# Graph attention and expert layer: Relu of q and k twice on ScalarE, the second normalisation on GpSimd

## The edit

ScalarE reads each product of q and k from PSUM twice: once to write the rounded half, and once to write Relu back into the same PSUM bank, from which VectorE takes the rest. The full-precision copy in SBUF and VectorE's cast are gone. The transposed tokens for the router are split in hi and lo as well; the router weights stand as two halves side by side (16 columns), and the sum of both halves is taken with a matrix `fold` where the logits are transposed. The second normalisation moves from ScalarE to GpSimd, right behind its root, and two of the four tiles are scattered ahead of the root instead of three.

```diff
+                    def apply2(g, q, pair):                       # GpSimd
+                        pool.wait_ge(rstd_ready["2"], g + 1)
+                        if not early(g, 1):
+                            wait_apart(pool, scattered[q], rows_of(q, pair))
+                        for t in range(T):
+                            i = pool.tensor_scalar(rows[:, q, t, 0:D], x1[:, t, :], rstd["2"][:, t:t + 1],
+                                                   norm_bias["2"][:, t:t + 1], ALU.mult, ALU.add)
+                        i.then_inc(xn2_ready, 1)
...
+                    EARLY_TILES = T // 2
...
-                            scatter(g - 2, 1 - q, range(T - 1))
+                            scatter(g - 2, 1 - q, range(EARLY_TILES))
                         if not first:
                             root("2", g - 1, xn2_ready)
+                            apply2(g - 1, q, pair)
                         if not early(g):
-                            scatter(g - 2, 1 - q, range(T - 1, T))
+                            scatter(g - 2, 1 - q, range(EARLY_TILES, T))
...
                     def qk(g, u):                                 # ScalarE
                         act.wait_ge(qk_psum, 4 * g + u + 1)
-                        if not early(g, 1):
-                            act.wait_ge(probT_psum, 4 * g)
-                        act.activation(qk_f[:, u, :], bank[4 + u][:], ACT.Relu,
-                                       bias=bias_qk[:, u // C, u % C:u % C + 1]).then_inc(qk_ready, 1)
+                        bias = bias_qk[:, u // C, u % C:u % C + 1]
+                        act.activation(qk_hi[:, u, :], bank[4 + u][:], ACT.Relu, bias=bias).then_inc(qk_hi_ready, 1)
+                        act.activation(bank[4 + u][:], bank[4 + u][:], ACT.Relu, bias=bias).then_inc(qk_relu, 1)
...
-                        if not first:
-                            apply2(g - 1, q, pair)
                         if not last:
                             qk(g + 1, 0)
...
-                            act.copy(xn2T[:, c, :], bank[2 + c][:]).then_inc(xn2T_ready, 1)
+                            act.copy(xn2T_hi[:, c, :], bank[2 + c][:]).then_inc(xn2T_hi_ready, 1)
...
                     def qk(g, u):                                 # VectorE
-                        dve.wait_ge(qk_ready, 4 * g + u + 1)
-                        dve.tensor_copy(qk_hi[:, u, :], qk_f[:, u, :]).then_inc(qk_hi_ready, 1)
-                        dve.wait_ge(qk_hi_ready, 4 * g + u + 1)
-                        lo_of(qk_lo[:, u, :], qk_f[:, u, :], qk_hi[:, u, :], False).then_inc(qk_lo_ready, 1)
+                        dve.wait_ge(qk_relu, 4 * g + u + 1)
+                        lo_of(qk_lo[:, u, :], bank[4 + u][:], qk_hi[:, u, :], False).then_inc(qk_lo_ready, 1)
+
+                    def route_in(g, c):
+                        dve.wait_ge(xn2T_hi_ready, 2 * g + c + 1)
+                        lo_of(xn2T_lo[:, c, :], bank[2 + c][:], xn2T_hi[:, c, :], False).then_inc(xn2T_lo_ready, 1)
...
                             for u in range(2 * C):
+                                if u == C and not first:
+                                    for c in range(C):
+                                        route_in(g - 1, c)
                                 qk(g + 1, u)
...
-                            i = pe.matmul(bank[2][0:E, :], router_t[:, c, :], xn2T[:, c, :], start=(c == 0), stop=(c == C - 1))
+                            pe.matmul(bank[2][0:2 * E, :], router_t[:, c, :], xn2T_hi[:, c, :], start=(c == 0), stop=False)
+                        for c in range(C):
+                            pe.wait_ge(xn2T_lo_ready, 2 * g + c + 1)
+                            i = pe.matmul(bank[2][0:2 * E, :], router_t[:, c, :], xn2T_lo[:, c, :], start=False, stop=(c == C - 1))
...
-                            i = pe.transpose(bank[3][:, t * E:(t + 1) * E], logitsT[:, t * P:(t + 1) * P], ident[0:E, 0:E])
+                            i = pe.matmul(bank[3][:, t * E:(t + 1) * E], logitsT[:, t * P:(t + 1) * P], fold[:], start=True, stop=True)
```

More of the change, by code:

```diff
@@ L111, in build_program @@
             router_rows = sb(ph, "router_rows", [E, D], F32)
-            router_t = sb(ph, "router_t", [P, C, E], F32)
+            router_t = sb(ph, "router_t", [P, C, 2 * E], F32R)
+            fold = sb(ph, "fold", [2 * E, E], F32)
             minus_half = sb(ph, "minus_half", [P, T], F32)
@@ L130, in build_program @@
             prob = sb(ph, "prob", [P, T, N], F32)
-            qk_f = prob
             oT_hi = sb(ph, "oT_hi", [P, C, N], F32R)
@@ L136, in build_program @@
             rows = sb(ph, "rows", [P, 2, T, ROW], F32)
-            xn2T = sb(ph, "xn2T", [P, C, N], F32)
+            xn2T_hi = sb(ph, "xn2T_hi", [P, C, N], F32R)
+            xn2T_lo = sb(ph, "xn2T_lo", [P, C, N], F32R)
             neg_max = sb(ph, "neg_max", [P, T], F32)
@@ L147, in build_program @@
             norm_bias = {n: sb(ph, f"norm_bias{n}", [P, T], F32) for n in "12"}
-            logitsT = sb(ph, "logitsT", [E, N], F32)
+            logitsT = sb(ph, "logitsT", [2 * E, N], F32)
             logits = sb(ph, "logits", [P, T, E], F32)
@@ L194, in build_program @@
             qk_psum = sem("qk_psum")
-            qk_ready = sem("qk_ready")
+            qk_relu = sem("qk_relu")
             qk_hi_ready = sem("qk_hi_ready")
@@ L219, in build_program @@
             xn2T_psum = sem("xn2T_psum")
-            xn2T_ready = sem("xn2T_ready")
+            xn2T_hi_ready = sem("xn2T_hi_ready")
+            xn2T_lo_ready = sem("xn2T_lo_ready")
             logitsT_psum = sem("logitsT_psum")
@@ L248, in build_program @@
             router_psum = sem("router_psum")
+            router_hi_made = sem("router_hi_made")
             router_made = sem("router_made")
@@ L414, in _ @@
                     root("2", G - 1, xn2_ready)
+                    apply2(G - 1, 1, G // 2 - 1)
                     write_ids(G - 1, 1, G // 2 - 1)
@@ L448, in apply1 @@
                         norm("1", xn, x_norm).then_inc(xn_ready, 1)
-                    def apply2(g, q, pair):
-                        act.wait_ge(rstd_ready["2"], g + 1)
-                        if not early(g, 1):
-                            act.wait_ge(scattered[q], rows_of(q, pair))
-                        norm("2", rows[:, q], x1).then_inc(xn2_ready, 1)
                     def xnT(g, c):
@@ L522, in route_in @@
                             act.wait_ge(xn2T_psum, 2 * g + c + 1)
-                            act.copy(xn2T[:, c, :], bank[2 + c][:]).then_inc(xn2T_ready, 1)
+                            act.copy(xn2T_hi[:, c, :], bank[2 + c][:]).then_inc(xn2T_hi_ready, 1)
                     def route_logits(g):
                         act.wait_ge(logitsT_psum, g + 1)
-                        act.copy(logitsT[:], bank[2][0:E, :]).then_inc(logitsT_ready, 1)
+                        act.copy(logitsT[:], bank[2][0:2 * E, :]).then_inc(logitsT_ready, 1)
                     def route_exp(g):
@@ L548, in _ @@
                     experts(range(0, 4))
-                    apply2(G - 1, 1, G // 2 - 1)
                     route_exp(G - 2)
@@ L704, in _ @@
                     dve.wait_ge(router_psum, 1)
-                    dve.tensor_copy(router_t[:].rearrange("p c e -> p (c e)"), bank[7][:, 0:C * E])
+                    router_f = bank[7][:, 0:C * E].rearrange("p (c e) -> p c e", c=C)
+                    dve.tensor_copy(router_t[:, :, 0:E], router_f).then_inc(router_hi_made, 1)
+                    dve.tensor_tensor(fold[:], ident[0:2 * E, 0:E], ident[0:2 * E, E:2 * E], ALU.add)
                     biases = bank[7][:, C * E:C * E + C * (E + 2)].rearrange("p (c e) -> p e c", c=C)
                     dve.tensor_copy(b1_all[:], biases[:, 0:E, :])
+                    dve.wait_ge(router_hi_made, 1)
+                    lo_of(router_t[:, :, E:2 * E], router_f, router_t[:, :, 0:E], False)
                     dve.tensor_copy(bias_qk[:], biases[:, E:E + 2, :]).then_inc(router_made, 1)
@@ L784, in graph @@
                         projected(g, 1)
+                        if last:
+                            for c in range(C):
+                                route_in(g - 1, c)
                     def rest_of_v(g, i):
@@ L828, in _ @@
                     finish_routing(G - 2, 0)
-                    experts(range(0, 9))
+                    experts(range(0, 6))
+                    for c in range(C):
+                        route_in(G - 1, c)
+                    experts(range(6, 9))
                     route_choose(G - 1)
@@ L911, in route_logitsT @@
                     def route_logitsT(g):
-                        pe.wait_ge(xn2T_ready, 2 * g + 2)
+                        pe.wait_ge(xn2T_hi_ready, 2 * g + 2)
+                        pe.wait_ge(xn2T_lo_ready, 2 * g + 1)
                         for c in range(C):
-                            i = pe.matmul(bank[2][0:E, :], router_t[:, c, :], xn2T[:, c, :], start=(c == 0), stop=(c == C - 1))
```

(4 more changed lines are left out.)

## The program it belongs to

```python
x = x + gnn(layernorm(x), adj)       # per graph
x = x + moe(layernorm(x))            # over all 16384 tokens

def gnn(x, mask):
    v, q, k = relu(x @ Wv + bv), relu(x @ Wq + bq), relu(x @ Wk + bk)
    scores = q @ k.T
    att = softmax(scores * mask - NEG * (1 - mask))
    return relu(att @ v @ Wo + bo)

def moe(tokens):                     # 8 experts, the best 2 of each token
    probs = softmax(tokens @ router_w.T)
    rw, re = top_k(probs, 2); rw = rw / max(rw.sum(-1), 1e-12)
    out = tokens
    for e in range(8):
        y = gelu(tokens @ w1[e] + b1[e]) @ w2[e] + b2[e]
        out = out + combine[:, e] * y    # combine holds rw at re, else 0
    return out
```

## Baseline

| | before |
|---|---|
| median of 3 runs | 1677.18 us |
| profiled execution, time | 1676.97 us |
| profiled execution, span | 1675.1 us |
| TensorE (PE) busy | 1445.9 us, 86% |
| VectorE (DVE) busy | 1306.4 us, 78% |
| ScalarE (ACT) busy | 899.3 us, 54% |
| GpSimd (POOL) busy | 1009.5 us, 60% |

### One profiled run, no edit

How to read it: one execution, slowest core, us unless ns; L and a number is a source line. 1 busy time by engine, 2 the same in 40 slices (tenths; PEclk the granted TensorE clock), 3 DMA queues, 4 the chain that set the end, 5 groups by cost and what they waited for, 6 DMA issues and landing times. The chain is left out here.

```text
span 1675.1 us, 38161 instructions
## 1 busy us (share of the span) xinstructions
PE 1445.9 (86%) x9486; PEld 1226.1 (73%) x9487; DVE 1306.4 (78%) x3778; ACT 899.3 (54%) x1922; POOL 1009.5 (60%) x815
## 2 busy tenths in 40 slices
PE   6999999999999999999999993488888888888880
PEld 5877777787787777777876771488777778777770
DVE  6888898898898888888887886377777777777770
ACT  4555555555455455455555544266666666666660
POOL 3245645545546546456455446277877878787785
PEclk9999999999999999999999996699999999999995
DMA  9233343333333333333332222387777777777764
GB/s 307 90 124 120 110 136 114 118 130 113 114 133 109 114 137 106 114 140 107 111 142 99 103 100 78 98 136 129 129 127 127 123 124 130 124 129 127 123 91 47
DMA packets 144924, 202.47 MB, mean 121 GB/s; under 512 B 13220, under 2 KB 102200, under 8 KB 144760
## 3 DMA queue, kind: packets, MB, share of 16 engines
q1 hardware_dynamic: 92608, 127.80, 24.0%
q0 software_dynamic: 52096, 74.11, 23.7%
q10 hardware_dynamic: 184, 0.15, 0.1%
HBM read 111.15 MB, written 90.85 MB: 121 GB/s over the span
## 5 line engine op out<-in xcount | busy, mean ns | idle before, releaser
L1145 POOL DMA_INDIRECT out_rows<-y,token x270 | 465.6, 1724 | 140.7 <-issue 71.6
L380 POOL DMA_INDIRECT rows_dram<-rows,slot x256 | 256.7, 1003 | 434.9 <-DVE slot L683 351.6
L1297 PE MATMUL bank<-xT_hi,now 128*128 128x256 f32 x540 | 163.7, 303 | 94.5 <-DVE xT_lo L1251 93.7
L1183 ACT ACTIVATE h_sb<-bank,b_all 128x256 f32<-128x256 f32 x270 | 113.5, 472 | 211.8 <-PE bank L1299 211.8
L1297 PEld LDWEIGHTS bank<-xT_hi,now 128*128 128x128 f32 x540 | 102.0, 189 | 118.4 <-issue 115.3
L494 ACT ACTIVATE prob<-prob,neg_max 128x512 f32<-128x512 f32 x128 | 92.2, 721 | 153.7 <-DVE neg_max L729 153.7
L1297 PE MATMUL bank<-w_hi,h_hi 128*128 x540 | 162.2, 300 | 1.3 <-DVE h_hi L1258 1.3
L574 DVE TENSOR_TENSOR w_hi<-prob,w_hi 128x512 fp32r<-128x512 f32 x128 | 149.3, 1166 | 4.4
L1299 PE MATMUL bank<-xT_hi,now 128*128 128x256 f32 x540 | 152.6, 283 | 0.0
L1298 PE MATMUL bank<-xT_lo,now 128*128 128x256 f32 x540 | 152.3, 282 | 0.0
L1298 PE MATMUL bank<-w_lo,h_hi 128*128 x540 | 150.8, 279 | 0.0
(11 more groups left out here) (188 smaller groups left out, 4673.0 us busy)
## 6 DMA issues: line engine op xcount, KB each, us to landing
xrow<-rows_dram SPq DMA_DIRECT2D x135, 272.0 KB, 2.8
adj_t<-in_adj SPq DMA_DIRECT2D x32, 1024.0 KB, 5.3
x_norm<-in_x SPq DMA_DIRECT2D x32, 512.0 KB, 3.5
x_res<-in_x SPq DMA_DIRECT2D x32, 512.0 KB, 3.9
out_rows<-x SPq DMA_DIRECT2D x32, 512.0 KB, 2.9
out_rows<-y,token POOLq DMA_INDIRECT x270
w_lo<-in_L_ffn_w SPq DMA_DIRECT2D x16, 256.0 KB, 6.0
rows_dram<-rows,slot POOLq DMA_INDIRECT x256, 2.5
```

Source lines behind the costliest of these rows:

```text
L380: pool.indirect_dma_start(rows_dram, bass.IndirectOffsetOnAxis(ap=slot[:, q, k, t:t + 1], axis=0), rows[:, q, t, :], None).then_inc(scatte ...
L1145: pool.indirect_dma_start(out, bass.IndirectOffsetOnAxis(ap=token[:, s, t:t + 1], axis=0), y[:, s, t, :], None, compute_op=ALU.add).then_i ...
L1183: i = act.activation(h_sb[:, s % HSLOTS, c, :], bank[2 + s % 2][:, c * BLOCK:(c + 1) * BLOCK], ACT.Gelu, bias=b1_all[:, bass.ds(e, 1), c:c ...
L1297: pe.matmul(dst, a_hi, b_hi, start=start, stop=False)
```

## A guess before measuring

TensorE and a GpSimd-VectorE loop bound a 31.08 us graph; GpSimd's loop becomes 28.2 + 2.0 = 30.2 us, perhaps 0.1 us returned. Counting 1.0 us for 31 graphs, 31 us off 1677 gives 1646 us, range 1620 to 1672.

## Timing with the edit

Faster: a run takes 3.0% less time than it did.

The changed kernel takes 1626.78 us (median of 4 runs, 1626.01 to 1628.8) against 1677.18 us for the kernel before beside it: ratio 0.9697, 95% interval 0.9681 to 0.9714, about 50 us less. The forecast was 1646 us in a range of 1620 to 1672.

The account below looks back on a forecast made before the run.

Parts of the forecast that it names:

- list of what would shorten the chain: Ahead of the masks: Relu not behind the second normalisation, casts gone, router products halved; together 2.5 to 3 us a graph.
- GpSimd becomes the limit: First-stage graph: with the normalisation in its loop, GpSimd sets the pace at 30.2 us a graph.
- The size of the normalisation on GpSimd: GpSimd's loop: four passes of some 0.5 us each, 2.0 us a graph added.
- The opposite case of the forecast: GpSimd pass costs 1.2 us, not 0.5: loop 33.0 us a graph, kernel 1737 us; chance of slower 0.09.
- Fewer collisions with VectorE may return some 0.1 us: GpSimd's loop: fewer collisions with VectorE might give back some 0.1 us a graph.
- The slack: From GpSimd's mask end to VectorE's second masking: 2.86 us, so the GpSimd loop alone would allow 28.22 us a graph.
- near 28.3 us a graph: First stage: the VectorE and TensorE chain, coming 2.5 to 3 us earlier, would allow about this length.
- two thirds of the gain: First stage: the share of the shorter chain's gain that GpSimd's longer loop, 30.2 us a graph, would eat.

## Afterwards

### Why the prediction was right in its direction and short in its size

**The main cause.** The rows that are normalised a second time held up TensorE; now they come in time, and the Relu of q and k no longer stands behind them on ScalarE. With only GpSimd's order changed and the normalisation moved, the kernel before took 1646.24 us against 1679.4 us, 33 of the 50 us; 18 us came with the order alone (1661.25 us), by which the root of the second variance stands behind four scatters instead of six. On TensorE it shows as a wait of 1.04 us ahead of the transposes of these rows, in one graph of the kernel before, and none after. The forecast's list of what would shorten the chain had the Relu, the casts and the router, but not this order.

**The rest comes only together.** A graph took 31.08 us before. With the normalisation moved, GpSimd's loop, from the first scatter of a graph round to that of the next, was the limit at 29.91 us a graph. Removing the casts and halving the router without putting the Relu into PSUM left 29.91 us (1643.63 us). The Relu in PSUM took a stall of 0.54 us off that loop and gave 29.36 us. Without the halved router, the rest of the change took 1656.18 us, 28 us more than with it: a small VectorE instruction then fell into GpSimd's mask and took 1.78 us instead of 0.19, and a graph 30.41 us. In the changed kernel it ends 0.11 us before the mask begins; nothing in the forecast foresaw this, so it is luck.

**"GpSimd becomes the limit": right.** In the changed kernel VectorE waits 0.94 us in every graph for GpSimd's mask or for an Exp that follows from GpSimd's root. With one needless pass of 0.55 us added to GpSimd, a graph went from 29.36 to 29.92 us.

**The size of the normalisation on GpSimd: right.** It was put at 2.0 us; the four passes measure 2.17 us, and with the gaps around them they lengthen GpSimd's piece by 1.92 us (from the end of the small product behind the root to the next scatter, 2.67 against 0.75). The opposite case of the forecast, 1.2 us a pass, did not come: a pass takes 0.55 us.

**The term that was mis-sized: "Fewer collisions with VectorE may return some 0.1 us".** GpSimd's piece of a graph, from the first scatter to the end of the mask, grew from 19.76 to 20.42 us only, by 0.66 us, so the rest of it gave back 1.92 - 0.66 = 1.26 us. The root of the first variance went from 1.49 to 1.04 us, the small product behind it from 0.47 to 0.20, the mask from 2.37 to 1.92. Most of this is not the removed casts: with the casts in place and only the order and the normalisation moved, the mask already took 1918 ns and a root 1040 ns. There the mask begins 4.67 us after VectorE's last difference of k from SBUF, and not beside it as before; that this made it shorter is read from the times and was not tried alone.

**The slack was counted too large.** The forecast took the 2.86 us from the mask's end to VectorE's second masking as GpSimd's to spare. But 0.49 us of them stay when VectorE waits: its start behind the wait and two small instructions on the gates. So the way from the mask to the next scatter is 8.96 us, not 8.46, 0.50 us longer; from the second masking on it is the same (8.46 and 8.47 us). The loop before, without the 2.86 us, was 31.08 - 2.86 = 28.22 us. So 28.22 + 1.92 - 1.26 + 0.50 = 29.38 us a graph, where the forecast had 30.2 (28.2 + 2.0) less 0.1. The two misses worked against each other, and the larger one made the gain larger: with about 1.7 us for 31 graphs it is near 53 us by this sum, 50 us as measured.

The Trainium skill's page "SBUF — State Buffer", section "Who interferes with whom", says that a VectorE instruction with two SBUF inputs contends with a GpSimd instruction that reads SBUF, and one with at most one SBUF input outside the two-port modes does not. The traces agree: with the difference of q reading SBUF twice, the longest normalising pass took 1089 ns against a median of 551; with one of its operands in PSUM, all 128 passes lie between 544 and 562 ns.

**A step that was too hopeful: "near 28.3 us a graph" for VectorE and TensorE.** In the changed kernel TensorE's weight loads wait 0.36 us a graph for the last Exp, of 29.4 us, so without that wait TensorE would stand near 29.0 us. This is an estimate from one trace, and a low one: the products themselves idle less there, 1.3 us for this Exp in 24 graphs. The forecast left out that the sum of the router halves costs 0.65 us more than the transposes, while the halved products gave 0.88 us. GpSimd therefore ate little, not two thirds of the gain: by this estimate both limits lie within some 0.4 us.

### What to carry to other kernels

When an engine becomes the limit by taking over work, count what its other passes will meet at their new times, and not only the work added. Look in the trace for instructions of one shape with two durations, and at which instruction of the other engine lies beside the long ones. Where a short instruction stands ahead of queued work and others wait for it, try its place in the order first: moving two of the six scatters behind it gave 18 us here, where the whole change gave 50.

### What was not expected of the hardware

Either engine can pay for a collision. With the Relu copy back in SBUF, a pass of GpSimd doubled to 1.08 us beside a difference of VectorE that kept its 0.68 us. With the router whole, a VectorE instruction on 32 columns, 192 ns in the changed kernel, took 1.78 us when it fell into GpSimd's mask. By the records GpSimd's pass had begun first in both, 0.06 and 0.19 us ahead, so these rows do not show what decides. The kernel with the whole router had less work on VectorE and was 28 us slower than the changed one.
